# Two-layer attention block on one core: V's weights rounded by ScalarE, a parallel first normalisation, and no preparations in the last image

## What was changed

- In the loop, ScalarE rounds V's weights (`wv_high`): blocks 0 and 1 behind its last work on the attention output, blocks 2 and 3 behind the four `x_high`. GpSimd only subtracts (`wv_low`): blocks 0 and 1 ahead of the four `x_normalise`, blocks 2 and 3 behind them.
- In the last pass, branches leave out V's weights, `x_normalise`, `x_high` and `x_low`. The statistics and the coefficients of the next image are still worked out.
- At the beginning, TensorE and VectorE wait for three small loads (constants and the norm's weights) instead of six; the three biases have a semaphore of their own and are loaded later, and the first loads of V's weights go ahead of them. Blocks 0 and 2 of the first image are normalised by GpSimd, blocks 1 and 3 by ScalarE.

```diff
 
 
         const_loaded = sem("const_loaded")
+        bias_loaded = sem("bias_loaded")
         x_loaded = [sem(f"x_loaded{c}") for c in range(KT)]
         wqk_loaded = [sem(f"wqk_loaded{s}") for s in range(2)]
         wp_loaded = sem("wp_loaded")
...
         wp_hi_done = sem("wp_hi_done")
         wp_ready = sem("wp_ready")
         xn_f32 = sem("xn_f32")
+        xn_f32_first = sem("xn_f32_first")
         xn_hi_done = sem("xn_hi_done")
         xn_ready = sem("xn_ready")
         qk_acc = sem("qk_acc")
...
 
             load_x(x, 0)
             sp.dma_start(const_sb[:, :], consts).then_inc(const_loaded, 16)
-            sp.dma_start(bqk_sb[:, :], bqk).then_inc(const_loaded, 16)
-            sp.dma_start(bo_sb[:, :], bo).then_inc(const_loaded, 16)
             sp.dma_start(nw_sb[:, :], nw).then_inc(const_loaded, 16)
             sp.dma_start(nb_sb[:, :], nb).then_inc(const_loaded, 16)
-            sp.dma_start(bv_all[:, :, :], bv.rearrange("(o l) n -> o l n", o=1).broadcast_to([P, LAYERS, C])).then_inc(const_loaded, 16)
             load_wqk(0, 0)
+            load_wv(0, 0)
+            load_wv(0, 1)
             load_wqk(1, 1)
-            for k in range(KT):
-                if k >= 2:
-                    sp.wait_ge(wv_ready, k - 1)
+            sp.dma_start(bqk_sb[:, :], bqk).then_inc(bias_loaded, 16)
+            sp.dma_start(bo_sb[:, :], bo).then_inc(bias_loaded, 16)
+            sp.dma_start(bv_all[:, :, :], bv.rearrange("(o l) n -> o l n", o=1).broadcast_to([P, LAYERS, C])).then_inc(bias_loaded, 16)
+            for k in range(2, KT):
+                sp.wait_ge(wv_ready, k - 1)
                 load_wv(0, k)
             load_wp(0)
 
...
                 wait_alone(sp, transposed, 2 * TILES * (i + 1))
                 load_res(i, 0, res_loaded_p)
                 load_res(i, 1, res_loaded_p)
-                for k in range(2, KT):
-                    sp.wait_ge(wv_ready, KT * (i + 1) + k - 1)
-                    load_wv(next_layer, k)
+                with sp.If(i < PASSES - 1):
+                    for k in range(2, KT):
+                        sp.wait_ge(wv_ready, KT * (i + 1) + k - 1)
+                        load_wv(next_layer, k)
                 for o in range(KT):
                     wait_alone(sp, out_ready, out_at(i, 2 * o + 1))
                     with sp.If(i < B):
...
             def split_wv(seq, k):
                 wait_alone(pool, wv_loaded[k % 2], 16 * (2 * seq + k // 2 + 1))
                 nc.gpsimd.tensor_scalar(wv_hi[:, k, :], wv_raw[k % 2][:, :], 1.0, 1.0, ALU.mult, ALU.mult).then_inc(wv_hi_done, 1)
+                wv_low(seq, k)
+
+            def wv_low(seq, k):
                 pool.wait_ge(wv_hi_done, KT * seq + k + 1)
                 nc.gpsimd.tensor_tensor(wv_lo[:, k, :], wv_raw[k % 2][:, :], f32(wv_hi[:, k, :]),
                                         ALU.subtract).then_inc(wv_ready, 1)
...
             nc.gpsimd.memset(scratch[:, 4:6], 0.0).then_inc(a_ready, SPLIT_CREDIT)
             nc.gpsimd.memset(scratch[:, 6:8], 0.0).then_inc(out_stored, STORE_CREDIT)
             split_wqk(0, 0, 0)
-            for c in range(KT):
-                x_normalise(0, c)
+
+            wait_alone(pool, chain, CHAIN)
+            for c in (0, 2):
+                nc.gpsimd.tensor_scalar(x_raw[:, c, :], x_raw[:, c, :], norm_a[:, c:c + 1], norm_b[:, c:c + 1],
+                                        ALU.mult, ALU.add).then_inc(xn_f32, 2)
             for k in range(KT):
                 split_wv(0, k)
             split_wqk(1, 1, 0)
...
                         if not (last and m + 2 >= PT_STEPS):
                             normalise(tile + m + 2, m + 2)
                 attn_split(pair, p, 2)
-                if last:
-                    pool.wait_ge(pv_done, pv_at(8 * pair + 7))
-                    split_wv(i + 1, 0)
                 attn_split(pair, p, 3)
                 if last:
-                    split_wv(i + 1, 1)
-                    for c in range(KT):
-                        x_normalise(i + 1, c)
-                    for k in range(2, KT):
-                        split_wv(i + 1, k)
+                    with pool.If(i < PASSES - 1):
+                        pool.wait_ge(pv_done, pv_at(8 * pair + 7))
+                        for k in range(2):
+                            wv_low(i + 1, k)
+                        for c in range(KT):
+                            x_normalise(i + 1, c)
+                        for k in range(2, KT):
+                            wv_low(i + 1, k)
 
             with pool.Fori(0, PASSES) as i:
                 hd0 = H * i
...
                 act.wait_ge(xn_f32, KT * seq + c + 1)
                 nc.scalar.copy(xn_hi[:, c, :], x_raw[:, c, :]).then_inc(xn_hi_done, 1)
 
+            def wv_high(seq, k):
+                wait_alone(act, wv_loaded[k % 2], 16 * (2 * seq + k // 2 + 1))
+                nc.scalar.copy(wv_hi[:, k, :], wv_raw[k % 2][:, :]).then_inc(wv_hi_done, 1)
+
             def attn_high(pair, p, k):
                 cols = slice(k * GROUP, (k + 1) * GROUP)
                 act.wait_ge(attn_ready, sum_at(8 * pair + 4 + k))
                 nc.scalar.copy(a_hi[:, bass.ds(p, 1), cols],
                                attn[:, cols].rearrange("p (o t) -> p o t", o=1)).then_inc(a_hi_done, 1)
 
-            for c in range(KT):
-                x_high(0, c)
+            def x_normalise_first(c):
+                nc.scalar.activation(x_raw[:, c, :], x_raw[:, c, :], ACT.Identity, bias=norm_b[:, c:c + 1],
+                                     scale=norm_a[:, c:c + 1]).then_inc(xn_f32_first, 1)
+
+            act.wait_ge(chain, CHAIN)
+            x_normalise_first(1)
+            act.wait_ge(xn_f32, 2)
+            nc.scalar.copy(xn_hi[:, 0, :], x_raw[:, 0, :]).then_inc(xn_hi_done, 1)
+            act.wait_ge(xn_f32_first, 1)
+            nc.scalar.copy(xn_hi[:, 1, :], x_raw[:, 1, :]).then_inc(xn_hi_done, 1)
+            x_normalise_first(3)
+            act.wait_ge(xn_f32, 4)
+            nc.scalar.copy(xn_hi[:, 2, :], x_raw[:, 2, :]).then_inc(xn_hi_done, 1)
+            act.wait_ge(xn_f32_first, 2)
+            nc.scalar.copy(xn_hi[:, 3, :], x_raw[:, 3, :]).then_inc(xn_hi_done, 1)
             act.wait_ge(setup_done, 2)
 
             def pair_steps(i, p, last):
...
                 other_half(8 * pair + 7, 7)
                 attn_high(pair, p, 3)
                 if last:
-                    for c in range(KT):
-                        x_high(i + 1, c)
+                    with act.If(i < PASSES - 1):
+                        for k in range(2):
+                            wv_high(i + 1, k)
+                        for c in range(KT):
+                            x_high(i + 1, c)
+                        for k in range(2, KT):
+                            wv_high(i + 1, k)
 
             with act.Fori(0, PASSES) as i:
                 hd0 = H * i
...
                     channel_stats(0, c - 1)
             channel_stats(0, KT - 1)
             group_spread(0)
-            dve.wait_ge(const_loaded, 16 * 6)
+            dve.wait_ge(const_loaded, 16 * 3)
             norm_coefs(0, 0)
+            for c in range(KT):
+                x_low(0, c)
+            dve.wait_ge(bias_loaded, 16 * 3)
             dve.wait_ge(setup_done, 1)
             nc.vector.tensor_scalar(bqk_sc[:, :], bqk_sb[:, :], qk_scale[:, :], None, ALU.mult).then_inc(setup_done, 1)
-            for c in range(KT):
-                x_low(0, c)
 
             def pair_steps(i, p, last):
                 pair = PAIRS * i + p
...
                 norm_coefs(i + 1, within(next_pass(i) // B, 0, LAYERS - 1))
                 for q in range(3):
                     output(i, lay, q)
-                for c in range(KT):
-                    x_low(i + 1, c)
+                with dve.If(i < PASSES - 1):
+                    for c in range(KT):
+                        x_low(i + 1, c)
                 for q in range(3, 8):
                     output(i, lay, q)
 
...
                 pe.wait_ge(chain, CHAIN * seq + 4)
                 group_average(seq, spread[:, :], slice(KT, 2 * KT))
 
-            pe.wait_ge(const_loaded, 16 * 6)
+            pe.wait_ge(const_loaded, 16 * 3)
             average_means(0)
             average_spreads(0)
 
```

## The program it belongs to

```python
for layer in (0, 1):
    xn = group_norm(x, 32 groups) * norm_w + norm_b        # per image
    q, k, v = split(qkv_w @ xn + qkv_b)                    # 8 heads of 64 channels
    p = softmax(q^T k / 8)                                 # 1024 x 1024 per head
    x = x + proj_w @ (p v) + proj_b
```

## Where the time went without the edit

| | before |
|---|---|
| median of three runs | 4341.12 us (4340.9 to 4341.15) |
| the profiled execution's own time | 4344.3 us |
| its span in the profile | 4342.5 us |
| TensorE matmul busy | 4288.1 us (99%) |
| VectorE busy | 3314.7 us (76%) |
| ScalarE busy | 2889.8 us (67%) |
| GpSimd busy | 2506.3 us (58%) |
| chain that ended last | TensorE 95%, VectorE 2%, GpSimd 1%, issue 1% |
| granted TensorE clock, mean | 0.999 |

### One profiled run, no edit

How to read it: one execution, slowest core, us unless ns; L and a number is a source line. 1 busy time by engine, 2 the same in 40 slices (tenths; PEclk the granted TensorE clock), 3 DMA queues, 4 the chain that set the end, 5 groups by cost and what they waited for, 6 DMA issues and landing times.

```text
span 4342.5 us, 89905 instructions
## 1 busy us (share of the span) xinstructions
PE 4288.1 (99%) x26692; PEld 3737.5 (86%) x26692; DVE 3314.7 (76%) x5483; ACT 2889.8 (67%) x5317; POOL 2506.3 (58%) x2406
## 2 busy tenths in 40 slices
PE   7999999999999999999999999999999999999999
PEld 6888888888888888888888888888888888888887
DVE  5777867788687786777867788687786878868778
ACT  4757847577474775757757477574765747667476
POOL 5655556565564655656566565565655646556465
PEclk9999999999999999999999999999999999999999
DMA  3232222322223222222222222222222222223222
GB/s 87 48 96 47 71 72 48 96 47 79 63 48 96 49 78 64 54 88 49 80 73 65 80 48 80 64 67 80 47 80 64 69 73 49 79 64 82 60 49 93
DMA packets 99933, 295.61 MB, mean 68 GB/s; under 512 B 15136, under 2 KB 15264, under 8 KB 99616
## 3 DMA queue, kind: packets, MB, share of 16 engines
q1 hardware_dynamic: 99616, 291.71, 24.9%
HBM read 123.88 MB, written 33.55 MB: 36 GB/s over the span
## 4 chain that ended last, share of the span: by engine, by line
PE 95%; DVE 2%; POOL 1%; issue 1%; ACT 0%; DMA 0%; DVEq 0%; SPq 0%; POOLq 0%
PE ps_t L743 21%; PE ps_g L697 15%; PE ps_o L755 11%; PE ps_o L756 11%; PE ps_s L734 11%; PE ps_s L732 11%; PE ps_s L697 7%; PE ps_t L697 5%; PE ps_o L697 3%; POOL x_raw L372 1%; DVE spread L586 0%; DVE rstd_bits L600 0%; DVE xn_lo L609 0%; DVE pt_lo L552 0%; DVE work L584 0%
## 5 line engine op out<-in xcount | busy, mean ns | idle before, releaser
L366 POOL TENSOR_SCALAR probs<-probs,row_rcp 128x1024 f32<-128x1024 f32 x1024 | 1151.0, 1124 | 1368.1 <-DVE row_rcp L547 1368.1
L543 DVE TENSOR_REDUCE row_min<-ps_s 128x1 f32<-128x1024 f32 x1024 | 1250.2, 1221 | 213.5 <-PE ps_s L734 198.7
L467 ACT CAST pt_hi<-ps_t 128x512 fp32r<-128x512 f32 x2048 | 1113.0, 590 | 431.8 <-PE ps_t L743 421.3
L552 DVE TENSOR_TENSOR pt_lo<-ps_t,pt_hi 128x512 fp32r<-128x512 f32 x2048 | 1309.0, 680 | 9.5 <-ACT pt_hi L467 5.0
L462 ACT ACTIVATE probs<-ps_s,row_min 128x1024 f32<-128x1024 f32 x1024 | 1151.0, 1124 | 210.9 <-DVE row_min L543 194.3
L743 PEld LDWEIGHTS ps_t<-const_sb,probs 128*128 128x128 f32 x8192 | 945.1, 140 | 180.2 <-DVE pt_lo L552 50.7
L743 PE MATMUL ps_t<-const_sb,probs 128*128 128x128 f32 x8192 | 1084.6, 274 | 3.6 <-DVE pt_lo L552 3.4
L755 PE MATMUL ps_o<-pt_hi,v_st 128*128 128x256 f32 x4096 | 1044.0, 288 | 0.0
L756 PE MATMUL ps_o<-pt_lo,v_st 128*128 128x256 f32 x4096 | 1014.9, 282 | 0.0
L734 PE MATMUL ps_s<-kl_st,q_st 128*128 128x512 f32 x2048 | 808.7, 395 | 0.0
L732 PE MATMUL ps_s<-kh_st,q_st 128*128 128x512 f32 x2048 | 806.8, 394 | 0.0
(11 more groups left out here) (110 smaller groups left out, 4916.0 us busy)
## 6 DMA issues: line engine op xcount, KB each, us to landing
wqk_raw<-in_wqk SPq DMA_DIRECT2D x130, 256.0 KB, 2.6
q_st<-kh_st SPq DMA_DIRECT2D x128, 256.0 KB, 2.9
q_st<-kl_st SPq DMA_DIRECT2D x128, 256.0 KB, 3.6
kh_st<-kh_st SPq DMA_DIRECT2D x128, 256.0 KB, 2.9
kl_st<-kl_st SPq DMA_DIRECT2D x128, 256.0 KB, 3.5
x_raw<-layer_out SPq DMA_DIRECT2D x36, 512.0 KB, 5.0
wv_raw<-in_wv SPq DMA_DIRECT2D x68, 256.0 KB, 3.6
x_raw<-in_x SPq DMA_DIRECT2D x32, 512.0 KB, 5.5
```

The source lines that it names most:

```text
L366: nc.gpsimd.tensor_scalar(probs[m % 2][:, :], probs[m % 2][:, :], row_rcp[:, m % 4:m % 4 + 1], 1.0, ALU.mult, ALU.mult).then_inc(probs_rea ...
L467: nc.scalar.copy(pt_hi[:, m // 2 % 2, 4 * half:4 * half + 4, (m % 2) * P:(m % 2 + 1) * P], ps_t[:, half, :].rearrange("p (b t) -> p b t", ...
L543: nc.vector.tensor_reduce(row_min[:, m % 4:m % 4 + 1], ps_s[:, m % 2, :], AX.X, ALU.min).then_inc(min_ready, 1)
L552: nc.vector.tensor_tensor(pt_lo[place], ps_t[:, half, :].rearrange("p (b t) -> p b t", b=4), f32(pt_hi[place]), ALU.subtract).then_inc(lo_ ...
```

## A guess before measuring

TensorE, busy 99% of the span, was taken to bound the kernel, with gains only at beginning, boundaries and end: 4341.1 - 5.5 - 3.5 - 3.5 = 4328.6, so about 4328.5 us, between 4324 and 4333.5.

## Timing with the edit

The edit hardly moved the run time (-0.36%).

The kernel after the change takes 4325.15 us (median of 7 runs, 4324.47 to 4326.72) against 4341.12 us before (7 runs, 4340.49 to 4341.18): 16.0 us less, ratio 0.9964 with an interval of 0.9954 to 0.9974.

What follows compares the result with a forecast made beforehand.

Steps and rivals of the forecast that it cites:

- The end: After TensorE's last matmul: without the unused image's low parts the last output follows at about 4333.3; about 5.5 us go.
- The beginning: Before the steady loop: earlier first matmul, normalising on two engines and earlier V's weights, partly lost to the clock; 3.5 us.
- 1.4 us for a load that TensorE no longer waits for: At the beginning: TensorE's first matmul waits from 10.56 to 11.99 for V's bias, which it doesn't need; 1.4 us.
- 1.5 us for normalising on two engines: At the beginning: GpSimd normalises four blocks in 6.82 us; on two engines the last block comes some 1.5 us sooner.
- 0.8 us for V's weights: At the beginning: V's weights, which end a TensorE stall at 35.35, are split behind the blocks and move ahead; 0.8 us.
- something for the clock: At the beginning: part of the gain may be lost because the clock has to rise; no separate size given.
- The boundaries: At the 15 image boundaries: with the rounding moved, TensorE's waits for VectorE's low parts shrink or go; 3.5 us in all.
- a tenth or two: At boundaries other than the two with long waits: a tenth or two of a microsecond gained.
- The new branches: In every image, on VectorE, ScalarE and GpSimd: low parts delayed 1.5 us past TensorE's need, about 4350 us; slower 0.04.

## Review

### Why the prediction was right, and where its terms were off

The forecast was 4328.5 us within 4324 to 4333.5; 4325.15 us is inside. The kernel is bound by TensorE (99% busy), and all the time came from the beginning, the boundaries between images and the end, as said. The three terms were sized unequally well, and two errors of opposite sign partly cancelled: that the sum was only 3.3 us too high owes something to luck.

- **The end, 5.5 us forecast: right.** VectorE's low parts for an image that nobody uses held the last outputs until 4339.0 us, 6.4 us past the last matmul (at 4332.57); without them the last output starts 0.04 us behind it, and the distance from the last matmul's start to the end of the span fell from 10.28 to 4.60 us. With the branches of the last image alone the kernel took 6.1 us less. What goes beyond the end lies in the last pass itself, 0.73 us shorter in that trace (231.14 us instead of 231.87), because GpSimd has no more work beside VectorE's last statistics and coefficients.

- **The beginning, 3.5 us forecast: a term too big.** With the beginning alone the kernel took 2.7 us less, with an interval that does not exclude no change; the trace shows TensorE 2.35 us sooner at its first transpose. The forecast added 1.4 us for a load that TensorE no longer waits for, 1.5 us for normalising on two engines and 0.8 us for V's weights, less something for the clock.
  - The 1.4 us was counted from where the statistics had been ready, but after the change they came 0.24 us later (10.80 instead of 10.56). TensorE's averaging started 1.05 us sooner (10.94 instead of 11.99), and the coefficients were ready 0.83 us sooner (16.82 instead of 17.65).
  - From the coefficients to TensorE's first matmul of the fourth block it took 9.12 us instead of 9.80, so the second engine brought 0.68 us and not 1.5. Together the fourth block reached TensorE 1.51 us sooner (25.94 instead of 27.45), where 2.9 us had been expected.
  - TensorE's matmuls of 512 columns first start 0.43 us apart and then 0.23, about 1.2 and 2.2 columns a nanosecond, which fits the clock's levels of 1.2 and 2.4 GHz; the profile's granted clock reads 1.00 over both stretches, so the level is read from the spacing alone. The faster spacing begins at 29.83 instead of 30.45, 0.62 us sooner. Behind the fourth block's first matmul two more matmuls than before ran at the slower spacing, and V's first matmul came only 1.11 us sooner (31.20 instead of 32.31): 0.40 us of the lead went there, as the forecast allowed for.
  - The stall for V's weights went and was worth 1.1 us, where 0.8 had been expected: V's tenth and eleventh matmul started 1.22 and 0.34 us behind the one ahead of them, and 0.23 each after the change.

- **The boundaries, 3.5 us forecast: the term that was too small.** With the loop's part alone (ScalarE rounds, GpSimd's subtractions in their new place) the kernel took 7.7 us less, the largest part of the 16.0 us. The forecast read only the waits that the profile lists by name: two long ones, of about 1.3 us each, for the low part of the next image's fourth block, and "a tenth or two" elsewhere. Two things were wrong with that.
  - It missed a stall at the end of every pass, where TensorE averages the spreads of the next image's statistics. No list of waits names it, because each is only 0.26 us: GpSimd's first split of V's weights stood beside VectorE's statistics chain (0.58 and 1.15 us for links of 0.16). Without it TensorE is 0.36 us further in the pass; some 0.1 us is lost again at the coefficients, where GpSimd's subtractions now stand, and 0.29 us a pass remains, 4.4 us in 15. With ScalarE rounding only blocks 0 and 1 of V's weights, this part was there in full (231.59 us a pass) and the rest was not (37.04 us a boundary).
  - The long waits are not a fixed cost. In the five profiled executions in which GpSimd still rounded blocks 2 and 3 (the kernel before, the branches of the last image alone, the beginning alone, the order alone, and ScalarE rounding blocks 0 and 1 only) there were 2, 1, 1, 1 and 1 of them, each at another boundary. The execution that the forecast was made from had the most, and ran 3.2 us above the median. What every boundary paid at the fourth block is 0.23 us, 3.5 us in 15 (the median boundary, from an image's last projection matmul to the next one's first transpose, took 37.07 us, and 36.83 us with the rounding moved). That by itself equals the forecast's 3.5 us, but by luck: the forecast had put most of it into two boundaries.

- **The new branches, named as the danger at 1.5 us a pass: nothing.** With the branches alone the passes and boundaries in the loop took what they took before (231.87 and 37.07 us).

**The main cause of the outcome.** Three parts that add up, each timed alone: 7.7 us because less of GpSimd's work on V's weights stands beside the VectorE operations that TensorE is about to need, 6.1 us because the last image's unused preparations no longer stand ahead of the last outputs, and 2.7 us because the beginning waits for less. In the first part order and engine both count. Putting both splits behind the last attention split frees the spreads whoever rounds, but with GpSimd still rounding the kernel took 4347.33 us, 5.7 us more, since TensorE then waited 0.77 us in each pass for the coefficients. With the rounding on ScalarE the same order costs about 0.1 us more there than before the change. At the fourth block the engine alone makes the difference: the order is the same with blocks 2 and 3 rounded by GpSimd or by ScalarE, and the median boundary takes 37.04 or 36.83 us.

What stays open: how often the long wait at the fourth block falls into a run that is not profiled, and so how much of the 7.7 us it is. A wait of 1.04 us for the same low part occurred once with the rounding moved and the rest as before, so it is rarer or cheaper there and not excluded. ScalarE rounding with GpSimd's work left in its old order was not run. That the two engines hold each other up at a shared port is not shown by these runs; they show that the operations end together, and that VectorE's are short again where GpSimd's work is moved.

### What to carry to other kernels

An engine that is idle some 40% of the time can still cost the bottleneck: look at what it runs beside a chain of short dependent operations, and compare each link's duration there with its duration alone. Stalls too short to appear in a list of waits are found by comparing how far an instruction starts behind the one ahead of it with the usual distance, and its place in the pass with that in another kernel; 0.3 us in each of 16 passes was worth more than the two waits that had names (about 2.5 us). Work that the last turn of a loop does for nobody costs what it puts ahead of the last store, and a branch that leaves it out was free here.

### What was not expected of the hardware

- GpSimd's operations can lengthen VectorE's small ones until they end themselves, also operations with one input: after the change, GpSimd's two subtractions stand beside the coefficients, and two links take 1.16 and 1.22 us, ending 0.03 us behind the subtractions (at 819.26 and 820.51). GpSimd and VectorE in the kernel after:

```profile
817.97 2.54 POOL L346 TENSOR_TENSOR pt_lo<-wv_raw,pt_hi 128x512 fp32r<-128x512 f32 x2
...
817.93 0.17 DVE L624 TENSOR_SCALAR neg_half<-var_eps 128x4 f32<-128x4 f32 x1
818.13 1.16 DVE L625 TENSOR_SCALAR seed<-var_eps 128x4 int32<-128x4 int32 x1
819.32 1.22 DVE L627 TENSOR_SCALAR rstd_bits<-seed 128x4 int32<-128x4 int32 x1
820.57 0.16 DVE L630 TENSOR_TENSOR work<-rstd_bits 128x4 f32<-128x4 f32 x1
```

- What these two still cost can be read from the last pass, which has neither: 231.16 us against 231.58 in the others (median). All of the 0.42 us lies at the matmul that needs the coefficients and the one behind it, and the change has not yet taken it.
- Which of the two engines comes first can change from boundary to boundary in one execution, though the program is the same: VectorE's second low part came ahead of GpSimd's third normalisation at two of 15 boundaries before and at three after. Before, each of these boundaries took 1.4 us more than the median; after, none did.
